# Moving the value projection's drain to ScalarE, and its bias through the output weight

**Profiler page.** The page is one execution under the profiler, slowest core; times in us unless marked ns, Lnnn a source line. Parts: engine busy times, 40 slices in busy tenths (PEclk is TensorE's granted clock), DMA queues, the critical chain, the costliest instruction groups (busy, mean ns, idle before and its releaser), DMA issues.

```text
span 1093.9 us, 27772 instructions
## 1 busy us (share of the span) xinstructions
PE 1064.7 (97%) x6780; PEld 959.9 (88%) x6780; DVE 859.9 (79%) x2981; ACT 698.2 (64%) x2161; POOL 658.7 (60%) x1349
## 2 busy tenths in 40 slices
PE   6599999999999999999999999999999999999998
PEld 4478998998998998998998998998999998999997
DVE  7478788788788788788888788888887887887764
ACT  6366657666666666666666666666666666666563
POOL 6465666665666666666656666656666656656444
PEclk9799999999999999999999999999999999999999
DMA  6267787787787787787777787787777787776632
GB/s 189 54 190 210 218 227 216 206 234 211 211 243 204 209 231 211 226 223 208 226 213 213 227 226 201 214 235 204 232 219 205 226 223 202 231 223 180 181 108 73
DMA packets 193659, 223.87 MB, mean 205 GB/s; under 512 B 22112, under 2 KB 170336, under 8 KB 193632
## 3 DMA queue, kind: packets, MB, share of 16 engines
q1 hardware_dynamic: 193632, 223.57, 71.8%
HBM read 126.75 MB, written 96.73 MB: 204 GB/s over the span
## 4 chain that ended last, share of the span: by engine, by line
PE 93%; POOL 2%; DVE 2%; DMA 1%; ACT 1%; issue 1%; SPq 0%; DVEq 0%; POOLq 0%; ACTq 0%
PE ps_qk L634 35%; PE ps_v L634 19%; PE ps_out L634 18%; PE ps_sc L652 12%; PE ps_ctx L667 9%; POOL k_parts L451 2%; DVE bn L791 0%; DMA shared<-turned 0%; DMA hT_in<-h_turned 0%; DMA turned<-shared 0%; PE ps_qk L686 0%; POOL rstd L425 0%; DVE w_lo L845 0%; DMA x_in<-in_x_dram 0%; DMA h_turned<-h_blocks 0%
## 5 line engine op out<-in xcount | busy, mean ns | idle before, releaser
L521 ACT ACTIVATE shared<-shared,neg_max 128x128 f32<-128x128 f32 x768 | 298.3, 390 | 270.3 <-DVE neg_max L806 270.3
L472 POOL TENSOR_SCALAR shared<-shared,inv_sum 128x128 f32<-128x128 f32 x768 | 269.5, 372 | 256.3 <-DVE inv_sum L826 256.3
L634 PE MATMUL ps_qk<-hT_hi,w_hi 128*128 128x512 f32 x576 | 230.9, 401 | 12.5 <-DVE k_parts L868 12.5
L634 PE MATMUL ps_qk<-hT_lo,w_hi 128*128 128x512 f32 x576 | 228.8, 397 | 0.0
L839 DVE STREAM_TRANSPOSE shared<-shared 128x768 f32<-128x768 f32 x122 | 119.4, 979 | 138.6 <-POOL shared L472 138.5
L634 PE MATMUL ps_qk<-hT_hi,w_lo 128*128 128x512 f32 x576 | 227.8, 395 | 0.0
L806 DVE CUSTOM_DVE_ANT_0 shared<-ps_sc,mask 128x128 f32<-128x128 f32 x768 | 171.7, 285 | 4.9 <-issue 2.5
L552 ACT ACTIVATE k_parts<-ps_qk,bias_qk 64x512 fp32r<-64x512 f32 x192 | 131.2, 683 | 65.9 <-PE ps_qk L634 63.5
L868 DVE SCALAR_TENSOR_TENSOR k_parts<-ps_qk,bias_qk,k_parts 64x512 fp32r<-64x512 f32 x192 | 141.6, 737 | 26.9 <-ACT k_parts L552 25.3
L652 PE MATMUL ps_sc<-k_parts,q_parts 128*128 128x256 f32 x1152 | 157.5, 281 | 0.0
L652 PEld LDWEIGHTS ps_sc<-k_parts,q_parts 128*128 128x128 f32 x1152 | 152.1, 188 | 0.2
(11 more groups left out here) (48 smaller groups left out, 1736.9 us busy)
## 6 DMA issues: line engine op xcount, KB each, us to landing
turned<-shared SPq DMA_DIRECT2D x488, 96.0 KB, 2.9
shared<-turned SPq DMA_DIRECT2D x122, 384.0 KB, 3.5
x_in<-in_x_dram SPq DMA_DIRECT2D x128, 192.0 KB, 3.5
x_res<-in_x_dram SPq DMA_DIRECT2D x128, 192.0 KB, 3.9
out_dram<-out_rows SPq DMA_DIRECT2D x128, 192.0 KB, 3.5
h_turned<-h_blocks SPq DMA_DIRECT2D x240, 96.0 KB, 2.0
hT_in<-h_turned SPq DMA_DIRECT2D x60, 384.0 KB, 5.0
adj_in<-in_adj_dram SPq DMA_DIRECT2D x32, 64.0 KB, 3.1
```

Of the source, the lines that this page charges most:

```text
L472: last = pool.tensor_scalar(probs[:, s % 2, h, :], probs[:, s % 2, h, :], inv_sum[:, h:h + 1], 1.0, ALU.mult, ALU.mult)
L521: last = act.activation(probs[:, s % 2, h, :], probs[:, s % 2, h, :], ACT.Exp, bias=neg_max[:, h:h + 1], scale=-1.0, accum_out=row_sum[:, ...
L634: last = pe.matmul(o, lhsT, rhs, start=(n == 0), stop=(n == 3 * C - 1))
```

**Old kernel.**

| quantity | value |
|---|---|
| median of three runs | 1097.62 us |
| time of the profiled execution | 1095.78 us |
| its span | 1093.9 us |
| PE (TensorE matmul) busy | 1064.7 us, 97% |
| PEld (weight load) busy | 959.9 us, 88% |
| DVE (VectorE) busy | 859.9 us, 79% |
| ACT (ScalarE) busy | 698.2 us, 64% |
| POOL (GpSimd) busy | 658.7 us, 60% |
| share of TensorE in the chain that ended last | 93% |
| VectorE's drain of the values (L879) | 128 times, median 558 ns |
| mean granted clock of TensorE, share of full | 0.992 |

**Task.**

```python
h = jnp.maximum(_layernorm(x, axis=-1), 0.0)
q = _heads(h @ Wq + bq)
k = _heads(h @ Wk + bk)
v = _heads(h @ Wv + bv)
scores = jnp.einsum('bhqd,bhkd->bhqk', q, k) / np.sqrt(HEAD_SIZE)
bias = jnp.where(graph_mask, 0.0, NEG)[:, None]
probs = jax.nn.softmax(scores + bias, axis=-1)
ctx = jnp.einsum('bhqk,bhkd->bhqd', probs, v)
...
x = x + ctx @ Wf + bf
```

**Change tried.** VectorE's drain of the value projection, which added the bias, becomes a plain copy on ScalarE behind the exponentials of the step. The bias vector is loaded as three columns instead of as a row on all partitions. Once, in steps 0 and 1, it is spread over the columns of a context buffer, split into high and low part by ScalarE and VectorE, multiplied by the output weight in nine matmuls, and added to the output bias. The first addition of the output bias to x (GpSimd, step 2) and the first output projection (TensorE, step 3) wait for this.

```diff
--- before.py
+++ after.py
@@ -51,6 +51,7 @@
     LOOPS_SP = (B - LEAD_X - FIRST) // RING
     BY_PE_FIRST = 2 * GROUP
     EARLY = -GROUP - 1
+    W_F_READY = 4
     END = B + LAG_C
     TAIL = B - GROUP - 1
     BY_PE = TAIL - 1
@@ -69,7 +70,7 @@
         w_hi = sb("w_hi", [P, 4, C, H], F32R)
         w_lo = sb("w_lo", [P, 4, C, H], F32R)
         bias_qk = sb("bias_qk", [P, TILES])
-        bv_rows = sb("bv_rows", [P, H])
+        bv_cols = sb("bv_cols", [P, C])
         bf_rows = sb("bf_rows", [P, H])
         ident = sb("ident", [P, P])
         minus_half = sb("minus_half", [P, 1])
@@ -133,6 +134,10 @@
         zeroed = sem("zeroed")
         consts_ready = sem("consts_ready")
         w_hi_ready = sem("w_hi_ready")
+        bv_hi = sem("bv_hi")
+        bv_split = sem("bv_split")
+        bv_projected = sem("bv_projected")
+        bias_ready = sem("bias_ready")
         w_lo_ready = sem("w_lo_ready")
         bn_done = sem("bn_done")
         moments = sem("moments")
@@ -390,7 +395,8 @@
                 if isinstance(it, int) and s == START + 3:
                     load_w(W_K)
                 if isinstance(it, int) and s == START + 5:
-                    sp.dma_start(bv_rows[:], bv.rearrange("(a n) -> a n", a=1).broadcast_to([P, H])).then_inc(b_loaded, 16)
+                    with nc.allow_non_contiguous_dma("a bias, a column for each chunk of features"):
+                        sp.dma_start(bv_cols[:], bv.rearrange("(c p) -> p c", p=P)).then_inc(b_loaded, 16)
                     sp.dma_start(bf_rows[:], bf.rearrange("(a n) -> a n", a=1).broadcast_to([P, H])).then_inc(b_loaded, 16)
                     load_w(W_V)
                 if isinstance(it, int) and s == START + 7:
@@ -441,7 +447,7 @@
                 if not inside(it, s):
                     return
                 if isinstance(it, int) and s == 0:
-                    pool.wait_ge(b_loaded, 64)
+                    pool.wait_ge(bias_ready, 1)
                 wait(pool, x_res_loaded[s % X_RING], lap(it, s, X_RING) * 16)
                 pool.tensor_tensor(x_res[:, s % X_RING, :], x_res[:, s % X_RING, :], bf_rows[:], ALU.add).then_inc(x_bf_ready, 1)
 
@@ -557,6 +563,17 @@
                     return
                 act.wait_ge(p_turned, s - BY_PE + 1)
                 act.activation(p_half(s, 0), p_bank(0), ACT.Copy).then_inc(p_copied, 1)
+
+            def drain_v(it, s):
+                if not inside(it, s):
+                    return
+                wait(act, v_ready, count(it, s, plus=1))
+                act.activation(v_rows[:, s % V_RING, :], ps_v[:, 0:H], ACT.Copy).then_inc(v_drained, 1)
+
+            def bv_to_hi():
+
+                act.wait_ge(b_loaded, 64)
+                act.activation(cT_hi[:, 0, :, :], bv_cols[:, :, None].broadcast_to([P, C, P]), ACT.Copy).then_inc(bv_hi, 1)
 
             def ctx_to_hi(it, s):
                 if not inside(it, s):
@@ -597,9 +614,11 @@
                         ctx_to_hi(it, s - LAG_C)
                         ctx_to_hi(it, s - LAG_C + 1)
                         exps(it, s, range(HALF, NH))
+                        drain_v(it, s + LEAD_V)
                         copy_turned(it, s - 1)
                     elif s < B:
                         exps(it, s, range(NH))
+                        drain_v(it, s + LEAD_V)
                         copy_turned(it, s - 1)
                     if s == B:
                         ctx_to_hi(it, B - 2)
@@ -610,6 +629,9 @@
                 if s % 2:
                     ctx_to_hi(it, s - LAG_C)
                     ctx_to_hi(it, s - LAG_C + 1)
+                if s == 0:
+                    bv_to_hi()
+                drain_v(it, s + LEAD_V)
                 drain_qk(it, s, slice(0, 1 - s % 2))
                 if s + LEAD_N >= BY_PE_FIRST:
                     layer_norm(it, s + LEAD_N)
@@ -736,9 +758,18 @@
                                  lambda c: w_hi[:, i, c, cols], lambda c: w_lo[:, i, c, cols],
                                  stationary_w=True).then_inc(qk_ready, 1)
 
+            def project_bv():
+
+                pe.wait_ge(w_lo_ready, W_F_READY)
+                pe.wait_ge(bv_split, 1)
+                three_passes(ps_out[:, 0:H], lambda c: cT_hi[:, 0, c, :], lambda c: cT_lo[:, 0, c, :],
+                             lambda c: w_hi[:, W_F, c, :], lambda c: w_lo[:, W_F, c, :]).then_inc(bv_projected, 1)
+
             def project_out(it, s):
                 if not inside(it, s):
                     return
+                if isinstance(it, int) and s == 0:
+                    pe.wait_ge(bias_ready, 1)
                 if isinstance(it, int) and s == 0:
                     pe.wait_ge(w_lo_ready, W_F + 1)
                 wait(pe, out_ready, count(it, s))
@@ -768,6 +799,8 @@
                     if s % 2:
                         context(it, s - LAG_C)
                         context(it, s - LAG_C + 1)
+                    if s == 1:
+                        project_bv()
                     project_v(it, s + LEAD_V)
                     project_qk(it, s)
                     project_out(it, s - LAG_C)
@@ -870,13 +903,16 @@
                                                         ALU.add, ALU.subtract)
                     last.then_inc(qk_drained, 1)
 
-            def drain_v(it, s):
-                if not inside(it, s):
-                    return
-                if isinstance(it, int) and s == 0:
-                    dve.wait_ge(b_loaded, 64)
-                wait(dve, v_ready, count(it, s, plus=1))
-                dve.tensor_tensor(v_rows[:, s % V_RING, :], ps_v[:, 0:H], bv_rows[:], ALU.add).then_inc(v_drained, 1)
+            def split_bv():
+
+                dve.wait_ge(bv_hi, 1)
+                dve.tensor_tensor(cT_lo[:, 0, :, :], bv_cols[:, :, None].broadcast_to([P, C, P]),
+                                  cT_hi[:, 0, :, :].bitcast(F32), ALU.subtract).then_inc(bv_split, 1)
+
+            def add_biases():
+
+                dve.wait_ge(bv_projected, 1)
+                dve.tensor_tensor(bf_rows[:], ps_out[:, 0:H], bf_rows[:], ALU.add).then_inc(bias_ready, 1)
 
             def residual(it, s):
                 if not inside(it, s):
@@ -906,7 +942,6 @@
 
                 row_moments(0, s + LEAD_M)
                 turn_h_blocks(0, s + LEAD_B)
-                drain_v(0, s + LEAD_V)
                 invert_sums(0, s)
                 mask_and_max(0, s + 1)
                 qk_to_lo(0, s, slice(0, 1))
@@ -952,7 +986,9 @@
                     return
                 turn_h_blocks(it, s + LEAD_B)
                 row_moments(it, s + LEAD_M)
-                drain_v(it, s + LEAD_V)
+                if s == 1:
+                    split_bv()
+                    add_biases()
                 invert_sums(it, s)
                 if s % 2:
                     split_context(it, s - LAG_C)
```

**Predicted.** TensorE, busy 97% of the span, was taken as the bound, with zero change in the steady state. Idle 4.3, matmuls 1.6 and half rate 2.0 make 7.9 us; less 4.3 leaves +3.6: 1101.2 us, range 1098.8 to 1105.5.

**Effect.** New time over old: 1.0042, so close to no change.

The kernel with the change takes 1102.15 us (median of 6 runs, 1101.26 to 1103.94); the kernel before, run beside it, 1097.59 us (6 runs, 1097.02 to 1098.68). The ratio is 1.0042, with a 95% interval of 1.0029 to 1.0055, so the change costs about 4.6 us (0.0042 x 1097.59). The profiled execution after took 1102.58 us, 6.8 us more than the profiled one before (1095.78 us). That pair overstates the difference, because the profiled execution before was faster than any of the six runs of its kernel.

A forecast was written before the change was run, and what follows sets the result against it.

The forecast's parts named there:

- The steady part: Steps after the start: VectorE giving up 0.55 us and ScalarE taking about 0.42 us per step change the time by zero.
- TensorE idle ahead of the product: Start of step 1: TensorE waits for VectorE's split of the bias, done at about 60.5, and idles about 4.3 us.
- nine matmuls at full rate: Start of step 1: the nine passes of the bias product add 1.6 us (56.12 to 57.69).
- lost at half rate after the gap: Behind the idle stretch at step 1: matmuls run at half rate for a while, costing 2.0 us.
- waits and slow clock overtaken in the next three steps: Just behind the product: waits of 0.7 us (key drain) and 1.9 us (transposed probabilities), 1.7 us slow clock; 4.3 us back.
- One step that was off without harm: Behind the bias add: the reciprocal, and so the inputs of the overtaken waits, move only some 2.5 us later.
- The way to the other side: Before step 1: VectorE reaches the split a microsecond earlier, clock holds; about +0.7 us, 1098.3 us; within 0.2% had chance 0.18.

**Why the prediction was right.**

The prediction said 1101.2 us (1098.8 to 1105.5), with a chance of 0.78 on slower by over 0.2%. Measured were 1102.15 us (1097.59 us for the kernel before beside it), a ratio of 1.0042 (1.0029 to 1.0055), or +4.6 us where +3.6 were forecast.

**The main cause.** The nine matmuls of the bias product stand at the head of TensorE's program for step 1, and they need the low part of the bias, which VectorE makes only behind all its work of step 0 and the statistics of step 1. TensorE, on which the whole kernel hangs, stands idle for 4.4 us at that point and then runs at half rate for about 5 us. With the product put behind the scores of the same step, and everything else of the change kept, the kernel took 1097.63 us, a ratio of 1.0003 (0.9994 to 1.0012) to the kernel before: no loss. With the wait kept at the head of the step, and the product and the addition of its result taken out, it took 1100.84 us, a ratio of 1.0030 (1.0017 to 1.0042). So some 3.3 of the 4.6 us are the wait and its clock, and the product behind it about the rest; the intervals overlap, so only the larger share of the wait is clear, not its size to a tenth.

**The steady part gives nothing.** The prediction said that VectorE's relief (41 us less busy in the traces) buys nothing and that ScalarE's new copies (52 us more) cost nothing, because TensorE does not wait there and ScalarE idles before its key drain. The trace bears it out: TensorE is busy all of the 100 us from 500 to 600 with the change, and the idle time before the key drain only shrinks, from 0.75 to 0.39 us. Moving the drain alone, with the value bias left out, gave a ratio of 1.0007 (0.9998 to 1.0016), which is small beside 1.0042 but does not exclude 1 us. The drain put back on VectorE, with the bias product kept, gave 1.0059 (1.0045 to 1.0073), so the drain's place is not where the loss is.

**The terms of the sum, forecast and measured.** The two traces are compared between the starts of the same value projections, from projection 1 (in step 0) to projection 5.

| term | forecast | measured |
|---|---|---|
| TensorE idle ahead of the product | 4.3 | 4.5 |
| nine matmuls at full rate | 1.6 | 1.6 |
| lost at half rate after the gap | 2.0 | 2.4 |
| waits and slow clock overtaken in the next three steps | -4.3 | -4.1 |
| sum | +3.6 | +4.4 |

The idle term is the start of the product (61.42) less the place where the value projection would have begun (56.12 us in the trace before, and 0.79 us by which the later trace is late from the start-up). The half-rate term is 1.44 us in the product (3.01 instead of 1.57 us) and 0.97 us between the two value projections behind it (5.72 instead of 4.75 us). In the four traces with this gap that loss is 1.6, 2.2, 2.4 and 2.6 us, so the forecast of 2.0 lies among them and no single term is shown to be sized wrongly. The 4.1 us that came back are three items: the 0.7 us wait on the key drain and the 1.9 us wait on the transposed probabilities, both gone, and the slow stretch that used to follow the second, less a new wait of 0.35 us. Against the second trace of the kernel before, whose waits there are longer, 4.7 us came back and the sum is +3.8 us: the terms hold to about half a microsecond.

That the sum stands so near the measured +4.6 us is in part luck. It covers the steps up to projection 5 only. Between projections 1 and 120 the changed kernel's trace is 5.9 us longer than the first trace of the kernel before and 4.3 us longer than the second, and 0.6 to 1.0 us of that is a drift that the prediction did not have (below).

In the kernel with the late product the same slack took up the matmuls: its 1.56 us of work ran at full rate ahead of the old waits, which shrank in turn (from 0.72 us to none and from 1.93 to 1.26 us), and the clock from 60 to 80 us was granted in full (0.91 before, 0.83 with the change).

**One step that was off without harm.** The prediction had the reciprocal of the row sums move by 2.5 us behind the addition of the biases. It moved by 4.0 us (60.40 to 65.15, less the 0.8 us by which the whole trace is late), because the product that VectorE waits for ran at half rate. TensorE was so late by then that the transposed probabilities were still there before it. With VectorE's drain in that queue too the reciprocal came 2.3 us later again, and a wait of 0.56 us on them was back.

**The way to the other side did not come.** The prediction's rival was that VectorE, relieved of two drains, reaches the split a microsecond earlier and the clock does not drop after the gap (it put this at +0.7 us; its own terms make +0.6). VectorE did not reach the split earlier: in the step before it still waits for ScalarE's high parts of the key and query tiles (0.90 and 0.36 us, 0.73 and 0.37 us in the kernel before), so it started the split 0.78 us later than it had started its drain at that place (60.72 and 59.94), which is just the start-up difference. The wait was 4.36 us with the drain on either engine. The clock did fall after the gap. The Trainium skill ("TensorE: Matmul & The Clock Gate", section "What's actually happening") says that the throttled state is the default and that activity releases it; the traces agree in so far as the starts of 384-column matmuls were 0.17 us apart before the gap, 0.32 us after it (at once in three traces, 0.9 us later in the fourth), and 0.17 us again some 5 us later with TensorE kept busy. That the throttled state is the default is not shown apart from this.

**What stays open.** From value projection 18 to 120, 102 steps in the steady part, the changed kernel takes 836.06 us, the one before 835.03 and 835.43 us in two traces, so 0.6 to 1.0 us of the total is none of the above. It is there with the drain on VectorE (836.26 us) and with every tensor at its old address (836.06 us), and the cause was not found. It is less than the timings resolve: the kernel with the late product has it too, and is equal to the kernel before within 0.12%. Nor was the other cure run, in which the product stays where it is and VectorE makes the low part earlier; the high part was there at 53.7 us, 7 us before VectorE began (60.72).

**What to carry to other kernels.**

- A set-up job that runs once is not free because it is small. Where the bounding engine meets it, ask how far the engine that feeds it lags behind at that point of its own program: here 1.6 us of matmuls cost 4.6 us at the head of a step and, within 0.12%, nothing at its end.
- A delay put just ahead of waits that exist already is partly paid by them. Walk the next steps in the timeline and subtract what is overtaken, the slow clock behind those waits included.
- Taking work off an engine for which the bounding engine does not wait moves busy shares and not the time.

**What the runs showed of the hardware.**

After a gap of 4.3 to 4.4 us TensorE ran at half rate at once in three of the four traces with that gap, and in the fourth, of the kernel with unused columns behind the bias, only 0.9 us later (the granted clock from 60 to 80 us was 0.91 there, 0.83 with the change). After the wait of 1.93 us in the kernel before, the following projection ran at 0.32 us between starts up to about 76 us; after one of 1.26 us in the kernel with the late product, the starts were 0.17 us apart from the second matmul on.

Two executions of the same kernel on one chip differed by 2.7 us (1096.81 and 1099.51 us; of the second there is no trace). The traces that there are differ in TensorE's waits on the transposed probabilities in the first dozen steps, which appear or not from one execution to the next: none after step 3 in the first trace of the kernel before, 0.38 us at step 9 in the second, 0.39 and 1.36 us with the late product. A difference of 1 us between two single traces of these kernels means little.
